# Row-wise running maxima on VectorE: one scan per image row over pairs of columns, in place of a maximum of pairs and scans over four rows

## The chip, the cores and the metric

The kernel runs on one core of one Trainium2 chip. The metric is the device time of one execution in microseconds (us), lower is better. Engines are called as in the profile: PE is TensorE, PEld its weight loads, DVE is VectorE, ACT is ScalarE, POOL is GpSimd, SP is the engine that here only issues DMAs. All data is float32.

## What is computed

The input `x` has 8 images of 32 channels and 512 x 512 pixels. Two layers follow each other. The first is a gated 1x1 convolution with an attention map of seven by seven taps; it is not touched here. The second layer, cut to what matters:

```
def layer1(x, W, b):                     # after a group normalisation of x
    x1 = cummax(x, axis=2)               # down the rows
    x2 = cummax(x, axis=2, reverse=True) # up the rows
    x3, x4 = running maxima along a row, from the left and from the right
    x_con = concatenate((x, x1, x2, x3, x4), axis=1)
    return einsum('bchw,oc->bohw', x_con, W[:, :, 0, 0]) + b
x = x + layer1(group_norm(x), W, b)
```

So each output pixel needs the value itself and four running maxima: from above, from below, from the left and from the right. The scale of the normalisation goes into the weights, so the maxima are taken of unnormalised values.

## The kernel before

The work has three stages, one after the other. **Stage A** reads `x` once for the statistics of the first normalisation. **Stage B** computes the first layer, writes its result `x1` to memory, and with it the running maximum from below (`ups`), since it goes through the rows from the last to the first. **Stage C**, the last, loads both, takes the three other maxima, multiplies by the weights and stores the output. The change is in stage C alone.

Stage C holds four images by 32 channels on the 128 partitions, so there are two sets (`g`). A set has 32 tiles of 16 rows (`STRIP`), two tiles to an iteration of the loop (`k` is 0 or 1, each with its own half of `xt` and `up`). A tile is worked on in groups of four rows (`ROWS_C`), in all 2 x 32 x 4 = 256 groups.

Each engine has its own queue, written out by hand in program order, and waits on semaphores:

- SP loads quarters of a tile of `x1` into `xt` (L739) and halves of `ups` into `up` (L745). A load waits until PE has used the same quarter of the tile before last (`y_pairs`). Each row in `xt` is 514 wide: column 0 and column 513 hold the lowest number, set once.
- DVE makes three row buffers, rings of eight rows: `down` (L932, the running maximum from above, row by row, each waiting for the row before), `right` (the maximum from the left) and `left` (from the right).
- PE multiplies row pairs: for each pair five blocks of eight matmuls (L830), in the order `xt`, `up`, `down`, `right`, `left`. It waits for `down_rows` for each pair, and for `right_rows` and `left_rows` once a group, ahead of its first pair.
- ACT takes the result out of PSUM with the bias (L792) into `yt`, and POOL stores it with four DMAs per four rows (L768). `yt` is double-buffered, and ACT waits for the store of the piece before last.

How `right` and `left` are made: `duos_of` (L941) takes the maximum of neighbouring columns, 257 pairs in each of four rows, into `duo`. One scan over all 1028 pairs gives the running maximum at the even columns (`scan_right`, L949); `scan_left` (L954) goes backwards over the same `duo` and gives the odd columns of `left`. So that a scan starts anew in each row, its step is `state = max(min(restart, state), duo)`, where the constant `restart` is the highest number except in the first place of each row, where it is the lowest. `fill_right` (L959) and `fill_left` (L965) fill in the columns between, each from one value of `xt` and the neighbouring scan result.

The order on DVE's queue in a group is: `duo`, `down` 0, `scan_right`, `down` 1, `scan_left`, `down` 2, `fill_right`, `down` 3, `fill_left`. `prepare(g)` (L900 to L920) computes the scaled weights ahead of each set; ahead of the first stand the sums (L877, L887 to L890), the filling of `restart` (L879, L883) and of the edge columns (L881), and a wait for the load of the weights `w_raw` (L892, loaded by L731).

In stage B, L553 makes the rows of `ups`, four in a row, and each waits for the one before it on the same engine.

Of the kernel before, what the change touches and what calls it, by code (L numbers as in the profile page):

```python
# [27 lines left out]
ALU = mybir.AluOpType  # L28
# [4 lines left out]
P = 128  # L33
LANES = 32
QUADS = P // LANES
STRIP = 16
# [12 lines left out]
LOWEST = -3.4028234663852886e38  # L49
HIGHEST = -LOWEST  # L50


def wait(eng, sem, value):

    if isinstance(value, int) and value <= 0:
        return
    eng.wait_ge(sem, value)  # L57
# [8 lines left out]
def build(nc, x, w_gated, w_plain, conv_b, w_att, att_b, mlp_w, mlp_b, w1, b1, same_group, eye, map_scale, y):  # L66
    B, C, H, W = x.shape
# [52 lines left out]
    with ExitStack() as ctx:  # L120
        def sb(name, shape, dt=F32, where=ctx):
            return where.enter_context(nc.sbuf_tensor(name, shape, dt))

        def sem(name):
            return ctx.enter_context(nc.semaphore(name))
# [124 lines left out]
        with ExitStack() as b:  # L250
# [20 lines left out]
            names = ("weights_loaded biased bias_set cleared w_scaled x_pair_sums pool_sums pool_maxes gate_ins gates gateds "  # L271
                     "convs_a convs_b fs_a fs_b reduced means maxes means_out maxes_out atts_a atts_b sigs_a sigs_b "
                     "products_a products_b x1s up_rows up_cleared squares").split()
            s_ = {k: sem(k) for k in names}
# [48 lines left out]
            with nc.Block() as block:  # L323
# [61 lines left out]
                def _(pool):  # L385
                    def body(img, j, u):
# [7 lines left out]
                        if got := stage(img, j, u, POOLED + 1):  # L394
                            _, _, n = got
                            v = slot(u, POOLED + 1)
                            rows = grw(xs[:, v, :])
                            pool.wait_ge(x_loaded[v], 16 * (uses(img, j, u - POOLED - 1, UNROLL) + 1))
                            wait(pool, pool_sums, n)
                            pool.tensor_tensor(pair_sum[:, :, :], rows[:, :, 0], rows[:, :, 1], ALU.add).then_inc(x_pair_sums, 1)  # L400
                            pool.wait_ge(x_pair_sums, n + 1)
                            wait(pool, gate_ins, n)
                            pairs = pair_sum[:, :, :].rearrange("p g (w d) -> p g w d", d=2)
                            pool.tensor_tensor(pool_sum[:, :, :], pairs[:, :, :, 0], pairs[:, :, :, 1], ALU.add).then_inc(pool_sums, 1)
# [271 lines left out]
        with ExitStack() as c:  # L676
            RING, PAIRS, ROWS_C = 8, 2, 4
            TILES = H // STRIP
# [6 lines left out]
            xt = sb("xt", [P, 2, STRIP, W + 2], where=c)  # L685
# [3 lines left out]

            right = sb("right", [P, RING, W + 2], where=c)  # L690
            left = sb("left", [P, RING, W + 2], where=c)
            duo = sb("duo", [P, ROWS_C * (W // 2 + 1)], where=c)
            restart = sb("restart", [P, ROWS_C * (W // 2 + 1)], where=c)
            yt = sb("yt", [P, 2, 2, PAIRS, W], where=c)

            names = ("c_weights summed sums_ready set_moments c_chain c_std c_scaled bias_mm set_ready "
                     "down_rows duos right_scans left_scans right_rows left_rows filled y_pairs y_out y_stored0 y_stored1 top_cleared").split()
            s_ = {k: sem(k) for k in names}
            (c_weights, summed, sums_ready, set_moments, c_chain, c_std, c_scaled, bias_mm, set_ready, down_rows, duos, right_scans, left_scans, right_rows, left_rows, filled, y_pairs, y_out, y_stored0, y_stored1, top_cleared) = (s_[k] for k in names)
            y_stored = (y_stored0, y_stored1)  # L700
            up_loaded = [[sem(f"up_loaded{k}_{p}") for p in range(2)] for k in range(2)]
            x1_loaded = [[sem(f"c_loaded{k}_{p}") for p in range(4)] for k in range(2)]
            QROWS, UROWS = STRIP // 4, STRIP // 2
# [21 lines left out]
            with nc.Block() as block:  # L725
# [148 lines left out]
                def _(dve):  # L874

                    for k in range(3):
                        dve.tensor_reduce(sums[:, :, k], x1_sums[:, k, :].rearrange("p (g n) -> p g n", g=SETS), AX_X,  # L877
                                          ALU.add).then_inc(summed, 1)
                    dve.memset(restart[:, :], HIGHEST).then_inc(filled, 1)  # L879
                    for k in range(2):  # L880
                        dve.memset(xt[:, k, :, 0:W + 2:W + 1], LOWEST).then_inc(filled, 1)  # L881
                    dve.wait_ge(filled, 3)
                    dve.memset(restart[:, 0::W // 2 + 1], LOWEST).then_inc(filled, 1)  # L883
                    dve.wait_ge(filled, 4)
                    dve.wait_ge(summed, 3)

                    dve.tensor_tensor(sums[:, :, 0], sums[:, :, 0], sums[:, :, 1], ALU.add).then_inc(summed, 1)  # L887
# [35 lines left out]
                    def down_row(g, i, k, n, h):  # L923

                        at = STRIP * n + h
                        ring = h % RING
                        wait(dve, y_pairs, (STRIP // 2) * n + h // 2 - RING // 2 + 1)
                        if h % QROWS == 0:
                            dve.wait_ge(x1_loaded[k][h // QROWS], 16 * ((TILES // 2) * g + i + 1))  # L929
                        if not (isinstance(at, int) and at == 0):  # L930
                            dve.wait_ge(down_rows, at)  # L931
                        dve.tensor_tensor(down[:, ring, :], xt[:, k, h, 1:W + 1], down[:, (ring - 1) % RING, :], ALU.max).then_inc(down_rows, 1)  # L932


                    def duos_of(g, i, k, n, h):

                        cols = xt[:, k, h:h + ROWS_C, :].rearrange("p r (w d) -> p r w d", d=2)
                        at = (STRIP // ROWS_C) * n + h // ROWS_C
                        wait(dve, left_scans, at)
                        dve.wait_ge(x1_loaded[k][h // QROWS], 16 * ((TILES // 2) * g + i + 1))  # L940
                        dve.tensor_tensor(duo[:, :].rearrange("p (r w) -> p r w", r=ROWS_C), cols[:, :, :, 0], cols[:, :, :, 1],  # L941
                                          ALU.max).then_inc(duos, 1)

                    def scan_right(k, n, h):
                        at, rows = (STRIP // ROWS_C) * n + h // ROWS_C, slice(h % RING, h % RING + ROWS_C)
                        wait(dve, y_pairs, (STRIP // 2) * n + h // 2 - RING // 2 + 2)
                        dve.wait_ge(duos, at + 1)  # L947
                        even = right[:, rows, :].rearrange("p r (w d) -> p (r w) d", d=2)[:, :, 0]
                        dve.tensor_tensor_scan(even, restart[:, :], duo[:, :], LOWEST, ALU.min, ALU.max).then_inc(right_scans, 1)  # L949

                    def scan_left(k, n, h):
                        at, rows = (STRIP // ROWS_C) * n + h // ROWS_C, slice(h % RING, h % RING + ROWS_C)
                        odd = left[:, rows, :].rearrange("p r (w d) -> p (r w) d", d=2)[:, :, 0]
                        dve.tensor_tensor_scan(odd[:, ::-1], restart[:, :], duo[:, ::-1], LOWEST, ALU.min, ALU.max).then_inc(left_scans, 1)  # L954

                    def fill_right(k, n, h):
                        at, rows = (STRIP // ROWS_C) * n + h // ROWS_C, slice(h % RING, h % RING + ROWS_C)
                        dve.wait_ge(right_scans, at + 1)
                        dve.tensor_tensor(right[:, rows, 1:W:2], xt[:, k, h:h + ROWS_C, 2:W + 1:2], right[:, rows, 0:W - 1:2],  # L959
                                          ALU.max).then_inc(right_rows, 1)  # L960

                    def fill_left(k, n, h):
                        at, rows = (STRIP // ROWS_C) * n + h // ROWS_C, slice(h % RING, h % RING + ROWS_C)
                        dve.wait_ge(left_scans, at + 1)
                        dve.tensor_tensor(left[:, rows, 1:W:2], xt[:, k, h:h + ROWS_C, 1:W:2], left[:, rows, 2:W + 1:2],  # L965
                                          ALU.max).then_inc(left_rows, 1)

                    def tile(g, i, k):

                        n = TILES * g + 2 * i + k  # L970
                        for h in range(0, STRIP, ROWS_C):
                            duos_of(g, i, k, n, h)
                            down_row(g, i, k, n, h)
                            scan_right(k, n, h)
                            down_row(g, i, k, n, h + 1)
                            scan_left(k, n, h)
                            down_row(g, i, k, n, h + 2)
                            fill_right(k, n, h)
                            down_row(g, i, k, n, h + 3)
                            fill_left(k, n, h)  # L980

                    def tiles_of(g, i):
                        for k in range(2):
                            tile(g, i, k)
# [73 lines left out]
```

## Time and profile before

| | |
|---|---|
| median of three runs | 7270.93 us (7250.12 to 7278.2) |
| the profiled execution, its own time | 7248.11 us |
| its span, from the first to the last instruction | 7246.6 us |
| DVE busy | 6478.4 us (89%) |
| PE busy | 5263.3 us (73%) |
| stage C | 4598 us to the end |
| mean granted clock of TensorE | 0.928 |

The durations in the rows below are of the one profiled execution. In a timeline, the first number is the start in us from the start of the span, the second how long it took in us, and "x4" says that four instructions are merged; brackets hold the idle time before it and what ended it. The duration of a DVE instruction can overlap the start of the next one. The ends of matmuls are modelled.

### The profile page before, as it was taken

To read this page: it belongs to the slowest core of one execution; us is meant where nothing else is said; L and a number is where in the kernel's file an instruction comes from. 1 tells how busy PE (TensorE), PEld (TensorE's weight loads), DVE (VectorE), ACT (ScalarE), POOL (GpSimd) and SP (SyncE) were. 2 spreads that over 40 slices of the span, in tenths; PEclk is the share of its full clock that TensorE was granted. 3 is DMA by queue.
4 is the path that set the end of the run, shared out by engine and by line. 5 is a ranking of instruction groups with operands and counts; after the bars stand their busy time and mean duration, and the time that the engine had idled before them with its cause. 6 is when DMAs were issued, how large, how long until landed. Compare 5 with 4: busy or idle time off the path is not lost. (4 is left out here: it accounts for less than half of the span.)

```text
span 7246.6 us, 191824 instructions
## 1 busy us (share of the span) xinstructions
PE 5263.3 (73%) x72024; PEld 2056.3 (28%) x72024; DVE 6478.4 (89%) x6987; ACT 2760.0 (38%) x3334; POOL 3824.9 (53%) x4116
## 2 busy tenths in 40 slices
PE   0001777777777777777777777788888888888888
PEld 0000332223233332333333322233333333333333
DVE  9998888888888888888888878799999999999999
ACT  0000555555555555555555555222222222222222
POOL 0001788888888787888888878322222222222222
PEclk9999888888888888888888889899999999999999
DMA  9996677777777887778777788898888888888886
GB/s 410 425 426 259 207 252 244 244 249 247 240 254 244 246 257 232 259 251 259 252 253 257 254 240 246 319 330 308 308 307 307 311 286 308 311 311 309 309 309 221
DMA packets 524922, 2039.32 MB, mean 281 GB/s; under 512 B 159424, under 2 KB 159808, under 8 KB 393328
## 3 DMA queue, kind: packets, MB, share of 16 engines
q1 hardware_dynamic: 339568, 1359.62, 51.3%
q0 software_dynamic: 184832, 671.50, 30.1%
q8 instruction: 480, 7.86, 0.5%
q14 instruction: 42, 0.34, 0.0%
HBM read 1208.47 MB, written 822.28 MB: 280 GB/s over the span
## 5 line engine op out<-in xcount | busy, mean ns | idle before, releaser
L605 PE MATMUL banks<-win,wa 32*32 32x512 f32 x32768 | 2470.0, 683 | 581.7 <-DMA win<-maps 390.9
L768 POOL DMA_DIRECT2D out_y<-yt x1024 | 611.0, 603 | 2041.5 <-ACT yt L792 2008.4
L615 PE MATMUL banks<-xs,w_mix_now 32*32 32x512 f32 x8192 | 1326.6, 683 | 311.6 <-DVE gated L578 196.7
L792 ACT ACTIVATE yt<-banks,st 128x512 f32<-128x512 f32 x1024 | 648.4, 684 | 1984.1 <-PE banks L830 1913.0
L615 PE MATMUL banks<-gated,w_mix_now 32*32 32x512 f32 x8192 | 1283.0, 656 | 42.6 <-issue 42.3
L432 POOL TENSOR_TENSOR fs<-fs,xs 128x2048 f32<-128x2048 f32 x256 | 1160.3, 4532 | 188.2 <-DVE ups_rows L553 185.4
L422 POOL DMA_DIRECT2D win<-maps x2048 | 1038.4, 510 | 259.3 <-DMA maps<-max_rows 138.8
L605 PEld LDWEIGHTS banks<-win,wa 32*32 32x32 f32 x32768 | 879.7, 111 | 928.9 <-issue 880.9
L442 ACT ACTIVATE banks<-banks,vecs 128x1024 f32<-128x1024 f32 x512 | 557.1, 1088 | 1376.6 <-PE banks L605 1376.4
L569 DVE TENSOR_REDUCE pool_max<-xs 128x256 f32<-128x1024 f32 x512 | 599.9, 1213 | 343.8 <-DMA xs<-in_x 343.2
L518 DVE SCALAR_TENSOR_TENSOR fs<-banks,fs 128x1024 f32<-128x1024 f32 x512 | 623.7, 1218 | 179.3 <-ACT banks L442 173.2
L553 DVE TENSOR_TENSOR ups_rows<-fs,ups_rows 128x512 f32<-128x512 f32 x1024 | 706.0, 689 | 32.8 <-POOL fs L432 6.5
L932 DVE TENSOR_TENSOR down<-xt,down 128x512 f32<-128x512 f32 x1024 | 689.1, 673 | 0.0
L830 PE MATMUL banks<-left,w_now 64*64 64x512 f32 x4096 | 553.4, 600 | 164.4 <-DVE left L965 164.4
L578 DVE SCALAR_TENSOR_TENSOR gated<-xs,shift,banks 128x1024 f32<-128x1024 f32 x512 | 631.0, 1274 | 29.8 <-ACT banks L491 29.5
L830 PE MATMUL banks<-right,w_now 64*64 64x512 f32 x4096 | 553.3, 601 | 128.1 <-DVE right L959 128.1
L210 DVE BATCH_NORM_STATS2 bn<-xa 128x6 f32<-128x512 f32 x1024 | 614.0, 677 | 18.2 <-DMA xa<-in_x 15.5
L446 ACT ACTIVATE fs<-banks,bias_now 128x1024 f32<-128x1024 f32 x512 | 568.6, 1111 | 138.7 <-PE banks L615 138.4
L400 POOL TENSOR_TENSOR pair_sum<-xs 128x1024 f32<-128x1024 f32 x256 | 608.1, 2375 | 9.4 <-DMA xs<-in_x 5.3
L391 POOL DMA_DIRECT2D xs<-in_x x256 | 145.9, 570 | 861.4 <-POOLq L163 656.9
L533 DVE TRANSPOSE_TENSOR_REDUCE map_cols<-fs 128x64 f32<-128x2048 f32 x256 | 590.3, 2306 | 0.5 <-issue 0.5
L954 DVE TENSOR_TENSOR_SCAN left<-restart,duo 128x1028 f32<-128x1028 f32 x256 | 586.2, 2290 | 0.0
(86 smaller groups left out, 6674.4 us busy)
## 6 DMA issues: line engine op xcount, KB each, us to landing
xa<-in_x SPq DMA_DIRECT2D x128, 2048.0 KB, 23.7
xs<-in_x POOLq DMA_DIRECT2D x256, 1024.0 KB, 11.2
x<-fs SPq DMA_DIRECT2D x256, 1024.0 KB, 5.1
ups<-ups_rows SPq DMA_DIRECT2D x256, 1024.0 KB, 8.6
xt<-x SPq DMA_DIRECT2D x256, 1024.0 KB, 8.3
up<-ups SPq DMA_DIRECT2D x128, 2048.0 KB, 11.6
out_y<-yt POOLq DMA_DIRECT2D x1024, 256.0 KB, 9.0
win<-maps POOLq DMA_DIRECT2D x2048, 64.0 KB, 5.3
```

Source lines behind the costliest of these rows:

```text
L210: last = dve.bn_stats(bn[:, at, A_STATS * t + k, :], xa[:, n % A_SLOTS, k * W:(k + 1) * W])
L422: pool.dma_start(win[LANES * r + tap:LANES * (r + 1):SHIFTS, k, :, HALO - tap:HALO - tap + W], rows).then_inc(win_loaded[k], 16)
L432: pool.tensor_tensor(fs[:, v, :], fs[:, v, :], xs[:, v, :], ALU.add).then_inc(x1s, 1)
L518: dve.scalar_tensor_tensor(rows, att_half[e], 1.0, rows, ALU.mult, ALU.mult, accum_out=x1_sums[:, e, bass.ds(n, 1)]).then_inc(products[e], 1)
L553: dve.tensor_tensor(dst, src, lower, ALU.max).then_inc(up_rows, 1)
L578: last = dve.scalar_tensor_tensor(rows_of(gated[:, (u - GATED) % 2, :], e), rows_of(xs[:, slot(u, GATED), :], e), shift[:, bass.ds(at, 1)] ...
L605: last = pe.matmul(banks[lanes(a), 4 + 2 * e + g, :], wa[lanes(r), h, e, :], win[lanes(r), (u - ATTEND) % 2, place, SHIFTS * h:SHIFTS * h ...
L615: last = pe.matmul(banks[lanes(a), 2 * e + g, :], w_now[lanes(a), i, :], src[lanes(a), W * (2 * g + e):W * (2 * g + e + 1)], start=(i == 0 ...
L768: pool.dma_start(y_v[bass.ds(P * g + HALF * half, HALF), j, bass.ds((STRIP // 2) * tile + PAIRS * p, PAIRS)], yt[HALF * j:HALF * (j + 1), ...
L792: act.activation(yt[:, p % 2, half, t, :], psum[2 * (pair % 4) + half][:, 0:W], ACT.Identity, bias=st[:, 6 + half:7 + half]).then_inc(y_ou ...
L830: last = pe.matmul(psum[bank + half][HALF * j:HALF * (j + 1), 0:cols], w_now[block_of, k, :], src[block_of, :], start=(k == FIRST), stop=( ...
L932: dve.tensor_tensor(down[:, ring, :], xt[:, k, h, 1:W + 1], down[:, (ring - 1) % RING, :], ALU.max).then_inc(down_rows, 1)
```

## The change

`duo` and `restart` go, with the semaphore `duos`. A row's scan takes the even and the odd columns of `xt` as its two inputs, and its step is `state = max(max(first, state), second)`. It starts from the lowest number by itself, so each row has a scan of its own, of 256 elements. `scan_right` reads the padded columns 0, 2, ... and 1, 3, ...; `scan_left` reads 513, 511, ... and 512, 510, .... The fills stay as they are, but wait for four scans. The order in a group becomes: `down` 0, `scan_right` 0, `down` 1, `scan_right` 1, and so on to 3, then `scan_left` 0, `fill_right`, `scan_left` 1, 2, 3, `fill_left`.

```diff
-            duo = sb("duo", [P, ROWS_C * (W // 2 + 1)], where=c)
-            restart = sb("restart", [P, ROWS_C * (W // 2 + 1)], where=c)
...
-                    dve.memset(restart[:, :], HIGHEST).then_inc(filled, 1)
                     for k in range(2):
                         dve.memset(xt[:, k, :, 0:W + 2:W + 1], LOWEST).then_inc(filled, 1)
-                    dve.wait_ge(filled, 3)
-                    dve.memset(restart[:, 0::W // 2 + 1], LOWEST).then_inc(filled, 1)
-                    dve.wait_ge(filled, 4)
+                    dve.wait_ge(filled, 2)
                     dve.wait_ge(summed, 3)
...
-                    def duos_of(g, i, k, n, h):
-
-                        cols = xt[:, k, h:h + ROWS_C, :].rearrange("p r (w d) -> p r w d", d=2)
-                        at = (STRIP // ROWS_C) * n + h // ROWS_C
-                        wait(dve, left_scans, at)
-                        dve.wait_ge(x1_loaded[k][h // QROWS], 16 * ((TILES // 2) * g + i + 1))
-                        dve.tensor_tensor(duo[:, :].rearrange("p (r w) -> p r w", r=ROWS_C), cols[:, :, :, 0], cols[:, :, :, 1],
-                                          ALU.max).then_inc(duos, 1)
-
-                    def scan_right(k, n, h):
-                        at, rows = (STRIP // ROWS_C) * n + h // ROWS_C, slice(h % RING, h % RING + ROWS_C)
-                        wait(dve, y_pairs, (STRIP // 2) * n + h // 2 - RING // 2 + 2)
-                        dve.wait_ge(duos, at + 1)
-                        even = right[:, rows, :].rearrange("p r (w d) -> p (r w) d", d=2)[:, :, 0]
-                        dve.tensor_tensor_scan(even, restart[:, :], duo[:, :], LOWEST, ALU.min, ALU.max).then_inc(right_scans, 1)
-
-                    def scan_left(k, n, h):
-                        at, rows = (STRIP // ROWS_C) * n + h // ROWS_C, slice(h % RING, h % RING + ROWS_C)
-                        odd = left[:, rows, :].rearrange("p r (w d) -> p (r w) d", d=2)[:, :, 0]
-                        dve.tensor_tensor_scan(odd[:, ::-1], restart[:, :], duo[:, ::-1], LOWEST, ALU.min, ALU.max).then_inc(left_scans, 1)
+                    def scan_right(k, n, h, r):
+                        if r == 0:
+                            wait(dve, y_pairs, (STRIP // 2) * n + h // 2 - RING // 2 + 2)
+                        row = xt[:, k, h + r, :]
+                        dve.tensor_tensor_scan(right[:, (h + r) % RING, 0:W:2], row[:, 0:W:2], row[:, 1:W + 1:2],
+                                               LOWEST, ALU.max, ALU.max).then_inc(right_scans, 1)
+
+                    def scan_left(k, n, h, r):
+                        row = xt[:, k, h + r, :]
+                        dve.tensor_tensor_scan(left[:, (h + r) % RING, 2:W + 2:2][:, ::-1], row[:, 3:W + 2:2][:, ::-1],
+                                               row[:, 2:W + 2:2][:, ::-1], LOWEST, ALU.max, ALU.max).then_inc(left_scans, 1)
 
                     def fill_right(k, n, h):
...
-                        dve.wait_ge(right_scans, at + 1)
+                        dve.wait_ge(right_scans, ROWS_C * (at + 1))
...
                     def fill_left(k, n, h):
...
-                        dve.wait_ge(left_scans, at + 1)
+                        dve.wait_ge(left_scans, ROWS_C * (at + 1))
...
                         for h in range(0, STRIP, ROWS_C):
-                            duos_of(g, i, k, n, h)
-                            down_row(g, i, k, n, h)
-                            scan_right(k, n, h)
-                            down_row(g, i, k, n, h + 1)
-                            scan_left(k, n, h)
-                            down_row(g, i, k, n, h + 2)
-                            fill_right(k, n, h)
-                            down_row(g, i, k, n, h + 3)
+                            for r in range(ROWS_C):
+                                down_row(g, i, k, n, h + r)
+                                scan_right(k, n, h, r)
+                            for r in range(ROWS_C):
+                                scan_left(k, n, h, r)
+                                if r == 0:
+                                    fill_right(k, n, h)
                             fill_left(k, n, h)
```

## Rows read from the trace of the kernel before

**Rows 1.** The page, part 1: busy us, share of the span, instructions

```profile
PE 5263.3 (73%) x72024; PEld 2056.3 (28%) x72024; DVE 6478.4 (89%) x6987; ACT 2760.0 (38%) x3334; POOL 3824.9 (53%) x4116
```

**Rows 2.** Windows: busy us per engine, granted clock, DMA share, GB/s; stages A and C

```profile
0.00:770.00 770.00, 61.77 (x862) 22.27 (x867) 708.53 (x1111) 37.84 (x43) 58.62 (x73) 1.00 0.88 364
...
4598.00:7246.60 2648.60, 2325.34 (x20564) 876.73 (x20564) 2619.55 (x2344) 650.11 (x1027) 610.96 (x1024) 0.99 0.86 304
```

**Rows 3.** Waits in stage C: us in total, times, longest

```profile
ACT yt L792 <- PE banks L830: 1913.0, 499, 17.8
...
PE banks L830 <- DVE left L965: 164.4, 253, 0.7
PE banks L830 <- DVE right L959: 128.1, 252, 1.9
ACT yt L792 <- DMA out_y<-yt: 71.1, 13, 6.5
...
DVE st L900 <- PE banks L816: 8.5, 2, 7.4
```

**Rows 4.** Timeline of DVE in one group of stage C

```profile
6079.30 0.69 DVE L932 TENSOR_TENSOR down<-xt,down 128x512 f32<-128x512 f32 x1
6079.90 2.30 DVE L949 TENSOR_TENSOR_SCAN right<-restart,duo 128x1028 f32<-128x1028 f32 x1
6082.11 0.67 DVE L932 TENSOR_TENSOR down<-xt,down 128x512 f32<-128x512 f32 x1
6082.70 2.30 DVE L954 TENSOR_TENSOR_SCAN left<-restart,duo 128x1028 f32<-128x1028 f32 x1
6084.91 0.67 DVE L932 TENSOR_TENSOR down<-xt,down 128x512 f32<-128x512 f32 x1
6085.49 1.23 DVE L959 TENSOR_TENSOR right<-xt,right 128x1024 f32<-128x1024 f32 x1
6086.63 0.69 DVE L932 TENSOR_TENSOR down<-xt,down 128x512 f32<-128x512 f32 x1
6087.23 1.23 DVE L965 TENSOR_TENSOR left<-xt,left 128x1024 f32<-128x1024 f32 x1
6088.36 1.23 DVE L941 TENSOR_TENSOR duo<-xt 128x1028 f32<-128x1028 f32 x1
6089.50 0.69 DVE L932 TENSOR_TENSOR down<-xt,down 128x512 f32<-128x512 f32 x1
```

**Rows 5.** Groups of DVE by form: count, busy us, mean ns, idle before

```profile
L932 DVE TENSOR_TENSOR down<-xt,down 128x512 f32<-128x512 f32 x1024 | 689.1, 673 | 0.0
...
L949 DVE TENSOR_TENSOR_SCAN right<-restart,duo 128x1028 f32<-128x1028 f32 x256 | 586.2, 2290 | 0.0
...
L965 DVE TENSOR_TENSOR left<-xt,left 128x1024 f32<-128x1024 f32 x256 | 312.1, 1219 | 0.0
```

**Rows 6.** Timeline of DVE in stage B, merged in twos, from overlapping windows

```profile
3000.15 1.41 DVE L553 TENSOR_TENSOR ups_rows<-fs,ups_rows 128x512 f32<-128x512 f32 x2
...
3000.87 1.42 DVE L553 TENSOR_TENSOR ups_rows<-fs,ups_rows 128x512 f32<-128x512 f32 x2
```

**Rows 7.** Timeline of PE in stage C

```profile
6007.00 1.09 PE L830 MATMUL banks<-left,w_now 64*64 64x512 f32 x8 [0.65 <-DVE left L965]
6007.88 1.07 PE L830 MATMUL banks<-xt,w_now 64*64 64x512 f32 x8
...
6015.46 1.09 PE L830 MATMUL banks<-right,w_now 64*64 64x512 f32 x8 [0.50 <-DVE right L959]
6017.20 1.09 PE L830 MATMUL banks<-left,w_now 64*64 64x512 f32 x8 [0.65 <-DVE left L965]
```

**Rows 8.** Chain of waits where stage C begins: start us, us

```profile
4599.35 2.58 DMA w_raw<-in_w
```

**Rows 9.** Timeline of DVE where stage C begins

```profile
4599.93 0.92 DVE L879 MEMSET restart<- 128x1028 f32 x1 [0.16 <-issue]
...
4601.38 0.16 DVE L890 TENSOR_SCALAR sums<-sums 128x2 f32<-128x2 f32 x1
```

**Rows 10.** The stores of L768: time from issue to landing

```profile
DMA to landing us min/median/max: 3.0/9.0/14.6
```

More of the change, by code:

```diff
@@ L691, in build @@
             left = sb("left", [P, RING, W + 2], where=c)
-            duo = sb("duo", [P, ROWS_C * (W // 2 + 1)], where=c)
-            restart = sb("restart", [P, ROWS_C * (W // 2 + 1)], where=c)
             yt = sb("yt", [P, 2, 2, PAIRS, W], where=c)
             names = ("c_weights summed sums_ready set_moments c_chain c_std c_scaled bias_mm set_ready "
-                     "down_rows duos right_scans left_scans right_rows left_rows filled y_pairs y_out y_stored0 y_stored1 top_cleared").split()
+                     "down_rows right_scans left_scans right_rows left_rows filled y_pairs y_out y_stored0 y_stored1 top_cleared").split()
             s_ = {k: sem(k) for k in names}
-            (c_weights, summed, sums_ready, set_moments, c_chain, c_std, c_scaled, bias_mm, set_ready, down_rows, duos, right_scans, left_scans, right_rows, left_rows, filled, y_pairs, y_out, y_stored0, y_stored1, top_cleared) = (s_[k] for k in names)
+            (c_weights, summed, sums_ready, set_moments, c_chain, c_std, c_scaled, bias_mm, set_ready, down_rows, right_scans, left_scans, right_rows, left_rows, filled, y_pairs, y_out, y_stored0, y_stored1, top_cleared) = (s_[k] for k in names)
             y_stored = (y_stored0, y_stored1)
```

## The prediction

> **What bounds the kernel now.** I read the page first, then a table of windows that splits the span into its three stages, then the waits and the timeline of the last stage. VectorE (DVE) is busy 89% of the span, more than any other engine [rows 1]. The change touches only the last stage. There the share is higher still: from 4598 us to the end, 2648.6 us, DVE is busy 2619.6 us, TensorE (PE) 2325.3 us and the DMA engines 0.86 of the time [rows 2]. The list of waits says who is late for whom: PE waits for the two DVE lines that complete `left` and `right`, about 250 times each, ScalarE waits for PE, and DVE's longest entry is 8.5 us in two pieces, when a new set of images is prepared [rows 3]. So DVE's queue sets the end of this stage, and each nanosecond taken from it in the steady loop comes off the run, as long as nothing else reaches its limit first.
>
> The timeline shows the queue's beat. One group of four image rows is nine instructions, from one `duo`-following `down` at 6079.30 us to the next at 6089.50 us: 10.20 us, with no idle time [rows 4]. The stage has 256 such groups (L949 is there 256 times, [rows 5]), 256 x 10.20 = 2611 us of its 2648.6. I take prices from one start to the next, not from durations. A duration overlaps the start behind it: the scan of 2.30 us at 6079.90 is followed at 6082.11, 2.21 us later [rows 4]. What one instruction takes of the queue is the distance between starts.
>
> **Prices per group before**, all from [rows 4]: four `down` rows 0.60 + 0.59 + 0.58 + 0.60 = 2.37 us; two scans of 1028 elements 2.21 + 2.21 = 4.42; two fills 1.14 + 1.13 = 2.27; one `duo` 1.14. Sum 10.20.
>
> **Removed: `duo` and its constant.** The 1.14 us of `duo` leave the queue entirely. The 0.92 us of filling `restart` [rows 9] go too, but I cost that at nothing. DVE has finished its opening work at 4601.38 + 0.16 = 4601.54 us [rows 9], and the next step of the chain waits for the load of `w_raw`, which lands at 4599.35 + 2.58 = 4601.93 us [rows 8]. That load hides the removal; without it about 1 us in total would be won.
>
> **Replaced: two scans of 1028 elements by eight of 256.** No row shows a short scan, so its price has to be built. Two lengths of a two-input operation are on the queue: 512 elements take 0.60 us (the `down` at 6079.30), 1028 take 1.14 us (`duo`) [rows 4]. That is 0.54/516 = 1.047 ns an element and 0.064 us fixed. A scan of 1028 takes 2.21 us. If a scan element costs two such element times, 2.094 ns, then 1028 of them are 2.153 us, and 0.057 us stay, nearly the fixed part of the other operation. That this comes out so evenly is my reason to take it. A scan of 256 is then 2.21 - 772 x 0.002094 = 0.593 us, and eight are 4.74 us. The bounds: below, no fixed part at all, 2.21 x 256/1028 = 0.550 us, eight 4.40 us. Above, the element at the plain price of 1.047 ns and all the rest fixed, 1.134 us a scan, so 1.40 us for 256 and 11.2 us for eight. The row nearest to the new instruction is the 512-element `down`, also a two-input operation, with a queue time of 0.60 us and visibly no 1.1 us start; so I stay near the lower end.
>
> Both inputs of the new scan step over every other element, and on the left side backwards. The scans of before read contiguous inputs, but write every other element, and the left one already runs backwards at the same 2.21 us. The two fills step by two on both inputs and on the output and take 1219 ns for 1024 elements, against 673 for 512 contiguous ones [rows 5]: 1.07 ns more per added element, so stepping by two costs nothing there. I add nothing for it.
>
> The Trainium skill, in Vector Engine (DVE) Microarchitecture Reference, section Measured stream behaviour on trn2, speaks against the change here: a port keeps its full rate only for runs of at least two adjacent words, and single words with a hop between them are slower. The fills' row contradicts it for a step of two, so the sum above goes by the row; what slower reads would do is the third rival.
>
> **Moved and added: the order and one wait.** `down` and `scan_right` now alternate, then come the four left scans with `fill_right` behind the first. The wait of `fill_right` for its last scan has a left scan of 0.59 us between, so it costs nothing, as the waits of `down` on `down` cost nothing now. `fill_left` is different: it waits for the instruction directly in front of it. The stage before has such a chain, where each row's maximum waits for the preceding one: starts at 3000.15 and 3000.87 us, 0.72 apart for 512 elements [rows 6], against 0.60 without the wait. So 0.12 us a group. Bounds: zero, and 0.2 if the semaphore of a scan is later than that of a maximum. Behind this wait on DVE stand the next group's rows, and PE waits for the fill; it is on the path. The instruction count per group goes from 9 to 14; I see no idle time between instructions of 0.6 us anywhere in [rows 4], so their issue costs nothing extra. No DMA is added or moved.
>
> **Sum.** 2.37 + 2.27 + 4.74 + 0.12 = 9.50 us a group, 0.70 less. Times 256: 179 us. The profiled execution took 7248.1 us (span 7246.6 and 1.5 around it), so it would be 7069 us. It lies 22.8 us under the median of the three runs, 7270.9; against that median the result is **7092 us**, 2.5% faster.
>
> **Does something else become late?** PE issues blocks of eight matmuls 0.86 us apart, ten blocks a group, 8.6 us (a block after a wait takes 0.88): a `left` block begins at 6007.00 us, the next group's `right` at 6015.46 and its `left` at 6017.20, with 0.50 and 0.65 us shown idle [rows 7]. In the new order, counted from the end of `fill_left`: PE starts `left` 0.14 us later and has nine blocks in front of the next `left`, the last of which, `right`, can start at 7.9. Its fill is done by then: 4 x (0.59 + 0.593) + 0.593 + 1.14 = 6.5, plus 0.14. So PE no longer stops for `right`, and waits about 0.7 us once a group, for `left`. The floor of 8.6 stays 0.9 us under DVE's 9.50. DVE's own waits for PE, on ring slots of eight rows, ask for the group before last, which PE ended earlier. The DMA share rises from 0.86 by 10.20/9.50 to 0.92. The stores land in 9.0 us at the median and 14.6 at most [rows 10]; ScalarE waited for them 71 us in 13 waits, and DVE never showed an idle moment behind that [rows 3].
>
> **Rivals.**
> First, **full durations**: scans that follow each other don't overlap. The scan's duration of 2.29 us [rows 5] less 1.617 gives 0.675 us for 256 elements, eight are 5.40, and the group 10.16: 10 us won, 7261 us, no difference to be measured. Against it: every pair in [rows 4] overlaps, by about 0.08 us. For it: no two scans stand back to back there, and the new order has three such places. If only those lose 0.08, it is 0.24 us a group, 61 us, and the time 7153; that is inside my range. The Trainium skill, in VectorE: DVE Perf Modes, section The DRAIN you can't avoid, says that the next operation doesn't start until the pipeline has emptied; the trace shows a start ahead of the recorded end.
>
> Second, **transfers**: if the stage's 304 GB/s at a share of 0.86 [rows 2] can't rise beyond a share of about 0.90, the rate stops at 318 GB/s; 2648.6 x 304/318 = 2532 us, 117 us won, 7154 us. For it: ScalarE's waits for the stores. Against: the first stage runs at a share of 0.88 over a window with idle DVE time in it, at 364 GB/s, and the code issues each load as soon as the same quarter of the tile before last is used up, so almost two tiles ahead.
>
> Third, **slower than before**: stepped reads hold up the scan. Place: the eight scans. Price: one more plain element time per element, three instead of two, 256 x 1.047 = 0.27 us a scan, 2.14 a group. The group is then 9.50 + 2.14 = 11.64, 1.44 over before, 369 us: 7640 us. It decides from a scan of (10.20 - 2.37 - 2.27 - 0.12)/8 = 0.68 us on, only 0.09 over my price. Against it: the fills in [rows 5]. For it: no scan with stepped inputs is in this trace. This is the outcome towards which the skill's rule on adjacent words points.
>
> **Chances.** Forecast 0.78; full durations 0.08 (within 0.5% of before); transfers 0.06 (faster); slower scans 0.08. About 0.5%, 36 us, is what a measurement here can tell from no change. So faster 0.84, same 0.08, slower 0.08. Range: the lower bound of the scan gives 0.34 us a group, 87 us, less: 7005. I begin at 7015. Upwards it takes in the back-to-back loss, the transfers, and 0.2 us for the wait: 7190. That leaves out 0.16 for the two other rivals and a little at the edges.
>
> **What the new profile would show.** Right: right and left scans of 128x256, 1024 each, with durations near 0.67 us and distances near 0.59; a group of 9.5 us; about 0.12 us between the last left scan and `fill_left` beyond the usual; PE's waits for the right fill almost gone and about 170 us for the left fill; DMA share 0.92. Wrong: a scan over 0.68 us, DVE idle behind PE or a store, or PE waits of the old size with DVE gaps.

## The result and the profile after

The changed kernel takes 7072.8 us (median of four runs, 7062.9 to 7105.7) against 7274.6 for the kernel before (four runs, one more than at first): ratio 0.9741, 95% interval 0.9717 to 0.9765 (the quotient of the two medians, 0.9723, lies inside it). The forecast was 7092 us in a range of 7015 to 7190. The profiled execution took 7071.6 us, against 7069 in the sum.

The windows by stage come first, since the change sits in one of them (columns as in [rows 2]: length, busy PE, PEld, DVE, ACT, POOL, granted clock, DMA share, GB/s):

```profile
0.00:770.00 770.00, 62.25 (x868) 22.48 (x878) 708.84 (x1111) 38.18 (x43) 59.14 (x74) 1.00 0.88 365
770.00:4598.00 3828.00, 2856.15 (x50608) 1150.79 (x50583) 3149.72 (x3533) 2070.22 (x2265) 3154.88 (x3018) 0.87 0.78 248
4598.00:7070.10 2472.10, 2265.46 (x20564) 907.91 (x20564) 2426.27 (x3623) 646.99 (x1027) 610.80 (x1024) 0.99 0.91 327
```

The DMA share of the last stage rose from 0.86 to 0.91 and its rate from 304 to 327 GB/s; the granted clock stayed at 0.99, so almost throughout at its upper level of 2.4 GHz. DVE is still busy for all but 46 us. Next, one group on DVE's queue in the timeline (start, duration), to be held against [rows 4]:

```profile
6087.28 0.69 DVE L927 TENSOR_TENSOR down<-xt,down 128x512 f32<-128x512 f32 x1
6087.88 0.68 DVE L935 TENSOR_TENSOR_SCAN right<-xt 128x256 f32<-128x256 f32 x1
6088.48 0.67 DVE L927 TENSOR_TENSOR down<-xt,down 128x512 f32<-128x512 f32 x1
6089.06 0.69 DVE L935 TENSOR_TENSOR_SCAN right<-xt 128x256 f32<-128x256 f32 x1
6089.66 0.67 DVE L927 TENSOR_TENSOR down<-xt,down 128x512 f32<-128x512 f32 x1
6090.25 0.69 DVE L935 TENSOR_TENSOR_SCAN right<-xt 128x256 f32<-128x256 f32 x1
6090.85 0.67 DVE L927 TENSOR_TENSOR down<-xt,down 128x512 f32<-128x512 f32 x1
6091.43 0.69 DVE L935 TENSOR_TENSOR_SCAN right<-xt 128x256 f32<-128x256 f32 x1
6092.03 0.67 DVE L940 TENSOR_TENSOR_SCAN left<-xt 128x256 f32<-128x256 f32 x1
6092.61 1.20 DVE L946 TENSOR_TENSOR right<-xt,right 128x1024 f32<-128x1024 f32 x1
6093.73 1.85 DVE L940 TENSOR_TENSOR_SCAN left<-xt 128x256 f32<-128x256 f32 x3
6095.61 1.23 DVE L952 TENSOR_TENSOR left<-xt,left 128x1024 f32<-128x1024 f32 x1
6096.76 0.69 DVE L927 TENSOR_TENSOR down<-xt,down 128x512 f32<-128x512 f32 x1
```

A group now takes 6096.76 - 6087.28 = 9.48 us, where it took 10.20. Read the distances between starts: four `down` rows 2.35 us, four right scans 0.60 each, the first left scan 0.58, `fill_right` 1.12, three left scans 1.88, `fill_left` 1.15. Three scans with no wait behind them are 1.77 (the covered wait, below); the other 0.11 us stand before `fill_left`, which starts 0.03 us after the scans have ended, while everything else starts ahead of its predecessor's end. 256 x (10.20 - 9.48) = 184 us. From the first sum of the last stage to the end of the span it is 7246.6 - 4598.7 = 2647.9 us before and 7070.1 - 4605.7 = 2464.4 after, 183.5 less. The span lost 176.5, because the stage began 7 us later.

Who waits for whom in the last stage (us in total, times, longest), to be held against [rows 3]:

```profile
ACT yt L790 <- PE banks L828: 1044.3, 350, 19.3
ACT yt L790 <- DMA out_y<-yt: 758.9, 132, 13.3
PE banks L828 <- DVE left L952: 165.6, 247, 1.9
...
PE banks L828 <- DVE right L946: 1.9, 1, 1.9
```

PE's wait for the right fill, 128 us before, is gone, and it stops once a group, for the left fill, 0.67 us each at the mean (165.6 us in 247 stops). New is the second line: ScalarE waited for stores 71 us before and waits 759 now. Whether that costs anything is asked below, of three kernels with fewer stores or without fills.

The cost of filling `restart` was put at nothing, as the load of `w_raw` hides it. The chain of waits of the changed kernel (start us, us) and DVE's timeline have the same picture:

```profile
4606.36 2.54 DMA w_raw<-in_w
```

```profile
4607.18 0.16 DVE L885 TENSOR_SCALAR sums<-sums 128x2 f32<-128x2 f32 x1
4609.62 0.16 DVE L895 COPY st<-banks 128x2 f32<-128x2 f32 x1 [2.28 <-PE banks L814]
```

DVE is done at 4607.34 us, the weights are there at 4608.90, and the next step follows that. The gap in front of this step (L895, L900 before) grew from 1.10 us to 2.28: the microsecond saved was spent waiting. From the first sum to this step it is 3.95 us before (4598.69 to 4602.64) and 3.92 after.

### The profile page after: what moved, and what is told of

It reads as the page before. It is cut to its first block and busy times, and to the rows that moved or that the text cites. A ratio compares the mean times of both kernels' runs of the same rounds, so it can differ in the third digit from the quotient of the medians.

```text
span 7070.1 us, 192779 instructions
## 1 busy us (share of the span) xinstructions
PE 5183.9 (73%) x72024; PEld 2081.2 (29%) x72024; DVE 6284.8 (89%) x8265; ACT 2755.4 (39%) x3334; POOL 3824.8 (54%) x4116
## 5 line engine op out<-in xcount | busy, mean ns | idle before, releaser
L615 PE MATMUL banks<-gated,w_mix_now 32*32 32x512 f32 x8192 | 1266.7, 653 | 53.5 <-issue 53.4
L935 DVE TENSOR_TENSOR_SCAN right<-xt 128x256 f32<-128x256 f32 x1024 | 702.3, 686 | 0.0
L828 PE MATMUL banks<-left,w_now 64*64 64x512 f32 x4096 | 553.3, 600 | 165.6 <-DVE left L952 165.6
L940 DVE TENSOR_TENSOR_SCAN left<-xt 128x256 f32<-128x256 f32 x1024 | 645.3, 674 | 0.0
```

Source lines behind the costliest of these rows:

```text
L615: last = pe.matmul(banks[lanes(a), 2 * e + g, :], w_now[lanes(a), i, :], src[lanes(a), W * (2 * g + e):W * (2 * g + e + 1)], start=(i == 0 ...
L935: dve.tensor_tensor_scan(right[:, (h + r) % RING, 0:W:2], row[:, 0:W:2], row[:, 1:W + 1:2], LOWEST, ALU.max, ALU.max).then_inc(right_scans, 1)
L940: dve.tensor_tensor_scan(left[:, (h + r) % RING, 2:W + 2:2][:, ::-1], row[:, 3:W + 2:2][:, ::-1], row[:, 2:W + 2:2][:, ::-1], LOWEST, ALU. ...
```

## The experiments

Stages A and B are the same in all kernels, but the last one's start lay anywhere between 4559 and 4619 us in the profiles. So single kernels are compared by the group and by the span of the last stage, from its first sum on DVE to the end; the ratios are of whole executions against the kernel before on the same chip.

**Short scans, pairs kept** (e2_duo_row_scans). The kernel before, each scan cut into four:

```diff
-                        even = right[:, rows, :].rearrange("p r (w d) -> p (r w) d", d=2)[:, :, 0]
-                        dve.tensor_tensor_scan(even, restart[:, :], duo[:, :], LOWEST, ALU.min, ALU.max).then_inc(right_scans, 1)
+                        for r in range(ROWS_C):
+                            of = slice(r * (W // 2 + 1), (r + 1) * (W // 2 + 1))
+                            dve.tensor_tensor_scan(right[:, (h + r) % RING, 0:W + 1:2], restart[:, of], duo[:, of], LOWEST, ALU.min, ALU.max).then_inc(right_scans, 1)
```

and the left scan alike, with the fills' and `duo`'s waits counting four scans.

> The kernel before, with the maximum of pairs and the constant kept, but each scan cut into four, one a row, of 257 pairs, in the old order. My theory: a scan costs 0.057 us fixed and 2.094 ns a pair, so six more scans a group cost 6 x 0.057 = 0.34 us: a group of 10.54 us, 88 us over before, about 7336 us for the profiled execution. Rival one, rows in scans of their own are what made the change faster: below 7248 us. Rival two, scans back to back pay their full duration of 0.675 us: 0.08 us more for each of six, a group of 11.0 us, about 7455 us.

Ratio 1.0116 (1.0098 to 1.0134), so slower than before. Its timeline on DVE:

```profile
6081.09 0.70 DVE L932 TENSOR_TENSOR down<-xt,down 128x512 f32<-128x512 f32 x1
6081.69 2.46 DVE L950 TENSOR_TENSOR_SCAN right<-restart,duo 128x257 f32<-128x257 f32 x4
6084.04 0.68 DVE L932 TENSOR_TENSOR down<-xt,down 128x512 f32<-128x512 f32 x1
...
6091.58 0.70 DVE L932 TENSOR_TENSOR down<-xt,down 128x512 f32<-128x512 f32 x1
```

A group takes 10.49 us. Four scans of 257 take 2.35 us, 0.588 each, back to back, against 2.21 for one of 1028. So the fixed part is (4 x 0.588 - 2.21)/3 = 0.047 us, and an element costs 2.10 ns. Rival one (rows in scans of their own are the gain) falls, and so does rival two (full durations): these scans are recorded with 0.704 us at the mean and yet start 0.588 us apart. Cutting the scans is a loss of 0.29 us a group; the change pays it back through `duo`.

**Two inputs, long scans** (e3_long_two_input_scans). The other half of the change alone:

```diff
-                        row = xt[:, k, h + r, :]
-                        dve.tensor_tensor_scan(right[:, (h + r) % RING, 0:W:2], row[:, 0:W:2], row[:, 1:W + 1:2],
-                                               LOWEST, ALU.max, ALU.max).then_inc(right_scans, 1)
+                        to, four = (v.rearrange("p r (w d) -> p (r w) d", d=2) for v in (right[:, h % RING:h % RING + ROWS_C, :], xt[:, k, h:h + ROWS_C, :]))
+                        dve.tensor_tensor_scan(to[:, :, 0], four[:, :, 0], four[:, :, 1],
+                                               LOWEST, ALU.max, ALU.max).then_inc(right_scans, 1)
```

> The changed kernel with its two-input scans over four rows at once, 1028 pairs each, in the order of the kernel before. Left out: the restart at the beginning of each row, so a running maximum goes on from row to row. My theory: it is the group of before without the maximum of pairs, 10.20 - 1.14 = 9.06 us, the profiled execution about 113 us under the changed kernel, 6960 us; PE's floor of 8.6 us is not reached. Rival, transfers: a DMA share over about 0.92 can't be had; the group then stays at 9.3 to 9.5 us, DVE shows idle time behind PE, PE behind ScalarE, ScalarE behind the stores.

Ratio 0.9617 (0.9596 to 0.9637). The last stage is 2357.1 us, 107 under the changed kernel.

```profile
6079.33 2.45 DVE L934 TENSOR_TENSOR_SCAN right<-xt 128x1028 f32<-128x1028 f32 x1
6081.54 0.83 DVE L927 TENSOR_TENSOR down<-xt,down 128x512 f32<-128x512 f32 x1
...
6088.39 2.45 DVE L934 TENSOR_TENSOR_SCAN right<-xt 128x1028 f32<-128x1028 f32 x1
```

9.06 us a group, as worked out. A scan over 1028 pairs with two stepped inputs from `xt` takes the same 2.21 us as one over `duo` and the constant. The rival of this run, transfers, falls: two windows of the stage show DVE busy throughout while the kernel draws 353 and 348 GB/s (columns as in [rows 2]).

```profile
4640.00:5700.00 1060.00, 1032.00 (x9376) 414.48 (x9372) 1060.00 (x937) 294.50 (x468) 280.17 (x468) 1.00 0.95 353
5950.00:6800.00 850.00, 826.89 (x7508) 331.86 (x7504) 850.00 (x751) 232.52 (x372) 225.08 (x376) 1.00 0.94 348
```

**Contiguous inputs** (e4_contiguous_scan_inputs). The prediction's third rival, slower than before, had its place in the stepped reads. Here the inputs of the right scan, and the left one alike, are halves of the row; the output still steps by two.

```diff
-                        dve.tensor_tensor_scan(right[:, (h + r) % RING, 0:W:2], row[:, 0:W:2], row[:, 1:W + 1:2],
+                        dve.tensor_tensor_scan(right[:, (h + r) % RING, 0:W:2], row[:, 0:W // 2], row[:, W // 2:W],
```

> The changed kernel with both inputs of every scan contiguous, the first and the second half of the row instead of its even and odd columns. So other columns are paired, and the running maxima are of the wrong pairs. My theory: stepping by two costs nothing, the scans keep 686 and 674 ns and 0.60 and 0.59 us from start to start, and the time stays within 10 us of 7072. Rival: part of the short scan's price is the stepped reading; the durations then fall, by up to 0.06 us, and the time by up to 120 us.

This kernel ran once, 7066.0 us, so it has no ratio. Its groups (mean ns behind the busy time), and the starts of two groups on DVE's queue:

```profile
L935 DVE TENSOR_TENSOR_SCAN right<-xt 128x256 f32<-128x256 f32 x1024 | 702.6, 686 | 0.0
...
L940 DVE TENSOR_TENSOR_SCAN left<-xt 128x256 f32<-128x256 f32 x1024 | 645.1, 673 | 0.0
```

```profile
6081.74 0.69 DVE L927 TENSOR_TENSOR down<-xt,down 128x512 f32<-128x512 f32 x1
...
6091.22 0.69 DVE L927 TENSOR_TENSOR down<-xt,down 128x512 f32<-128x512 f32 x1
```

The durations are 686 and 673 ns, against 686 and 674 with stepped inputs. By the starts, which count, the group is 9.48 us in both, and the stage 2464.5 us against 2464.4. Reading its inputs in steps of two words costs a scan nothing here.

**The wait in front of the left fill**, taken away (e1_cover_wait) and doubled (e8_chained_left_scans):

```diff
                             for r in range(ROWS_C):
-                                down_row(g, i, k, n, h + r)
+                                if r < ROWS_C - 1:
+                                    down_row(g, i, k, n, h + r)
                                 scan_right(k, n, h, r)
...
+                            down_row(g, i, k, n, h + ROWS_C - 1)
                             fill_left(k, n, h)
```

> The changed kernel, with the last down row of each group moved from in front of the last right scan to between the last left scan and the left fill. My theory: the left fill's wait for the instruction in front of it costs 0.10 to 0.12 us of DVE's queue a group, and the moved row covers it. The group goes from 9.49 to about 9.38 us, the profiled execution from 7071.6 to about 7043 us; about 0.4% less than the changed kernel, ratio to before near 0.970. PE's wait for the left fill falls by the same 0.11 us each. Rival: since ScalarE already waits 759 us for stores in the changed kernel, the stage is held by transfers and nothing is gained: 9.49 us a group stays and DVE shows idle time.

```diff
                         row = xt[:, k, h + r, :]
+                        if r > 0:
+                            dve.wait_ge(left_scans, ROWS_C * ((STRIP // ROWS_C) * n + h // ROWS_C) + r)
                         dve.tensor_tensor_scan(left[:, (h + r) % RING, 2:W + 2:2][:, ::-1], row[:, 3:W + 2:2][:, ::-1],
```

> The changed kernel, with each left scan after the first waiting for the left scan before it. It adds two waits for the instruction directly in front (the second scan's is covered by the fill between). My theory: each costs 0.11 us of the queue, the group goes from 9.49 to 9.71 us and the profiled execution to about 7071 + 56 = 7127 us. Rival: the 0.11 us measured at the left fill belong to the change of operation from scan to maximum and not to the wait; then nothing is added.

Covered: ratio 0.9713 (0.9696 to 0.9731); the stage 2427.4 us, 37 less. Chained: ratio 0.9843 (0.9816 to 0.9870); the stage 2538.5 us, 74 more. The covered wait's timeline, then the chained one's:

```profile
6087.53 1.85 DVE L940 TENSOR_TENSOR_SCAN left<-xt 128x256 f32<-128x256 f32 x3
6089.30 0.67 DVE L927 TENSOR_TENSOR down<-xt,down 128x512 f32<-128x512 f32 x1
6089.88 1.22 DVE L952 TENSOR_TENSOR left<-xt,left 128x1024 f32<-128x1024 f32 x1
```

```profile
6087.63 2.15 DVE L942 TENSOR_TENSOR_SCAN left<-xt 128x256 f32<-128x256 f32 x3
6089.81 1.23 DVE L954 TENSOR_TENSOR left<-xt,left 128x1024 f32<-128x1024 f32 x1
```

Three left scans to the next start: 1.77 us without a wait, 1.88 with one (the changed kernel), 2.18 with three. The first wait is 0.11 us, the two others 0.15 each; the latter were expected at 0.11. With the wait covered a group is 9.34 us, 0.14 less, of which 0.11 are the wait; the remaining 0.03 lie in the starts around the moved row and weren't separated. PE's wait for the left fill fell with it, from 165.6 to 131.6 us. The chained group is 9.77 us, where 9.71 was expected. Both rivals fall: the covered kernel isn't held at 9.48 us by transfers, and the chained waits do add time.

**Do the stores hold anything?** (e6_half_stores, e5_no_fills, e7_no_fills_half_stores)

```diff
-                        for j in range(2):
+                        for j in range(1):
                             for half in range(2):
                                 pool.dma_start(y_v[bass.ds(P * g + HALF * half, HALF), j,
```

> The changed kernel with two of the four stores of each piece left out, those of the odd rows, so half of the output isn't written. It tests whether ScalarE's 759 us of waiting for stores costs the changed kernel anything. My theory: nothing, DVE has no idle time behind it: the wait falls below 50 us, a group stays at 9.49 us, the time within 15 us of 7072. Rival: the stores already hold part of the stage, and the time falls by 30 us or more.

Ratio 0.9748 (0.9716 to 0.9780), the changed kernel's. The stage is 2466.9 us.

```profile
PE banks L828 <- DVE left L952: 168.0, 250, 1.9
...
ACT yt L790 <- DMA out_y<-yt: 10.2, 2, 5.2
```

ScalarE's 759 us of waiting fell to 10, and the time stayed. In the changed kernel this wait is slack, since PE waits for DVE behind it. Then the room below DVE:

```diff
-                                if r == 0:
-                                    fill_right(k, n, h)
-                            fill_left(k, n, h)
...
-                                    pe.wait_ge(right_rows, (STRIP // ROWS_C) * n + h // ROWS_C + 1)
+                                    pe.wait_ge(right_scans, ROWS_C * ((STRIP // ROWS_C) * n + h // ROWS_C + 1))
```

with the same for `left`, and both buffers set once at the start of the stage.

> The changed kernel without both fills: the odd columns of right and the columns between in left keep a constant set once, and PE waits for the scans instead. Left out: half of the two running maxima along a row. It asks what is late next. My theory: DVE needs 9.49 - 1.12 - 1.15 - 0.11 = 7.11 us a group, so PE's ten blocks of 0.86 us set 8.6 us if transfers allow it: 228 us under the changed kernel, about 6845 us. Rival, transfers: 327 GB/s over 9.49 us is 3.1 MB a group, in 8.6 us that would be 361 GB/s; if the most that the stage can have is 349 GB/s, seen so far with four-row scans, a group takes 8.9 us, and the time is about 6920 us, with PE waiting behind ScalarE and the stores.

> The kernel without fills and with half of the stores left out: both omissions together. If transfers hold the kernel without fills, this one falls to PE's floor of 8.6 us a group, about 6845 us, and is faster than the kernel without fills by what the transfers cost it. If PE already holds that one, the two are equal within 15 us.

Without fills the ratio is 0.9495 (0.9473 to 0.9516) and the stage 2290.9 us; with half of the stores gone too, 0.9421 (0.9402 to 0.9440) and 2241.5 us. The first of the two:

```profile
ACT yt L790 <- DMA out_y<-yt: 1480.9, 237, 12.8
...
DVE right L937 <- PE banks L828: 396.8, 247, 3.5
...
PE banks L828 <- ACT yt L790: 33.9, 36, 3.2
```

```profile
4640.00:5700.00 1060.00, 1050.43 (x9752) 561.33 (x9748) 872.14 (x1463) 297.19 (x487) 291.13 (x488) 1.00 1.01 365
5950.00:6800.00 850.00, 830.46 (x7676) 353.96 (x7672) 685.96 (x1151) 232.35 (x384) 229.01 (x384) 1.00 0.97 355
```

And a `left` block of PE in two groups that follow each other, in the kernel with half of the stores gone too:

```profile
6087.27 1.20 PE L828 MATMUL banks<-left,w_now 64*64 64x512 f32 x8
...
6095.86 1.21 PE L828 MATMUL banks<-left,w_now 64*64 64x512 f32 x8
```

Without fills DVE waits for PE, and PE stops 36 times behind ScalarE and the stores. The DMA engines are busy all the time in the first window (a share of 1.01 is to be read as full) and 0.97 in the second, at 365 and 355 GB/s. Half of the stores less take 49 us off the last stage; 33.9 us of it stand in the list as PE's stops, the rest isn't traced. The time without fills met neither the expected 8.6 us a group nor the rival's 8.9, it lies between. With half of the stores gone PE's blocks run without a stop, 8.59 us a group. So the stores do hold this stage when DVE's work is short enough: at 365 and 355 GB/s they did, with the long scans at 353 and 348 they did not, and the changed kernel draws 339 and 332 in the same windows. Where between the limit lies, no run shows.

**A faster version, beside the changed kernel on one chip.** The changed kernel again (e9), the covered wait again (e10), and with both fills in one instruction on top (e11):

```diff
-            right = sb("right", [P, RING, W + 2], where=c)
-            left = sb("left", [P, RING, W + 2], where=c)
+            sides = sb("sides", [P, 2, RING, W + 2], where=c)
+            right, left = sides[:, 0], sides[:, 1]
...
+                        own = bass.AP(own.tensor, own.offset, [list(own.ap[0]), [RING * (W + 2) + 2, 2]] + [list(d) for d in own.ap[1:]])
+                        near = bass.AP(near.tensor, near.offset, [list(near.ap[0]), [-1, 2]] + [list(d) for d in near.ap[1:]])
+                        dve.tensor_tensor(sides[:, :, rows, 1:W:2], near, own, ALU.max).then_inc(right_rows, 1)
```

> The changed kernel itself, unedited, as the side to compare the next two with on one chip. A group of 9.49 us and a ratio to before near 0.974.

> The kernel in which a down row covers the wait of the left fill, once more, beside the changed kernel on the same chip. A group of 9.34 us, 37 us under the changed kernel in the last stage, so a ratio to before about 0.005 lower than the changed kernel's. If the difference in the ratios is under 0.003, the 37 us seen in one profile are not a gain that can be relied on.

> On top of the covered wait, both fills of a group are one instruction over 2048 elements, behind the last scan and a down row. My theory: one instruction's fixed part of about 0.05 us goes, the group takes 9.29 us, 13 us under the covered wait, a ratio lower by 0.002, at the edge of what can be measured; PE gets right and left together and waits for them once a group, about 0.5 us. Rival: PE loses its early right block, and waits over 0.9 us a group while DVE stays ahead of it; then DVE shows idle time and nothing is gained.

| | median us | ratio (95%) | last stage us |
|---|---|---|---|
| changed kernel | 7042.2 | 0.9735 (0.9704 to 0.9766) | 2464.0 |
| covered wait | 7001.5 | 0.9681 (0.9651 to 0.9711) | 2427.5 |
| one fill | 6992.1 | 0.9655 (0.9626 to 0.9684) | 2411.9 |

```profile
6086.63 2.49 DVE L947 TENSOR_TENSOR sides<-xt,sides 128x2048 f32<-128x2048 f32 x1
6088.84 0.88 DVE L924 TENSOR_TENSOR down<-xt,down 128x512 f32<-128x512 f32 x1
```

The covered wait's 37 us in the last stage repeat to within 0.5 us, and its ratio is 0.0054 lower; all six of its executions (6994.5 to 7024.8 us) lie below all six of the changed kernel (7033.2 to 7070.1). The single fill takes 2.21 us where two took 2.25, the group 9.27, the stage 15.6 us less; the ratios of these two alone would not separate them, their intervals overlap. PE waits 0.46 us once a group, so the rival of a lost early block falls. By its median and its last stage the single fill is the fastest kernel seen here that leaves nothing out.

## Why the prediction was right

**The bound.** That DVE's queue sets the last stage, group by group, held: 0.72 us less a group came out as 183.5 us of stage, 256 x 0.72 = 184.

**The short scan.** It was put at 0.593 us, from the assumption that a scan element costs two plain element times. Eight scans were to be 4.74 us; in the changed kernel they are 2.40 + 0.58 + 1.77 = 4.75. The short scans over pairs give the fixed part and the slope apart, 0.047 us and 2.10 ns, against 0.057 and 2.094 in the working. By these two figures a scan of 256 is 0.585 us and eight are 4.68. The changed kernel's right scans stand at 0.60 each between `down` rows, and two of them in a row take 1.18 in the kernel with the covered wait (6084.65 to 6085.83 us), so a price moves by 0.01 or 0.02 us with its neighbours. That 4.74 and 4.75 agree so closely is in part luck; the 0.07 us between 4.68 and 4.75 are 17 us of the stage. Three left scans in a row, 1.77 us to the next start where the wait is covered, settle the first rival: they start 0.59 us apart, and the full duration of 0.67 is not paid.

**Stepped reads.** They were taken as free, from the fills' row, and the contiguous inputs confirm it; with that the third rival falls. The Trainium skill's rule in Vector Engine (DVE) Microarchitecture Reference, section Measured stream behaviour on trn2, by which single words with a hop between them slow a port, is not borne out for a step of two words: neither in the scans (686 ns and a group of 9.48 us either way) nor in the fills. No scan or fill here has a larger step to try it on.

**The removed maximum** was worth its 1.14 us: the long two-input scans without it made the group 9.06.

**The wait.** It was priced at 0.12 us from another pair of instructions, and 0.11 was measured. Its size depends on the two: 0.15 between two scans.

**The constant** cost nothing, as said, thanks to the `w_raw` load.

**The other engines.** One stop of PE a group, about 170 us in all for the left fill: 165.6. DMA share 0.92: 0.91. What the prediction did not foresee is ScalarE's wait for stores, 71 to 759 us. It named those waits as the case for the transfers rival, and treated them as harmless without a size; half of the stores removed showed that they are harmless in the changed kernel. The rival's ceiling of a share of 0.90 was also wrong: the changed kernel had 0.91 over the stage, and the kernel without fills 0.97 and more.

**The total.** The sum said 7069 us and the profiled execution took 7071.6, but part of that is chance: the groups gave 5 us more than the 179 forecast (the `down` rows 2.35 for 2.37 us; the fills together are the 2.27 of before, `fill_right` 0.02 shorter and `fill_left` 0.02 longer), and the last stage began 7 us later. Against the median the forecast of 7092 is 19 us above the 7072.8 measured, under the spread of the runs: the profiled execution of before lay 22.8 us under its median, that of after 1.2.

## What to carry to other kernels

Where one engine's queue is full, price it by the distance between starts, split each operation into a fixed part and an element price from two lengths, and count instructions against elements: six more fixed parts cost 0.29 us a group here, one pass over 1028 elements less saved 1.14. The Trainium skill, in VectorE: DVE Perf Modes, section The TRN2 errata, advises operands of 512 elements or more, since each instruction pays a fixed part; the fixed part is real, 0.047 us, yet scans of 256 were right because they let a whole pass go. If an independent instruction can stand between a waiting one and the one that it waits for, put it there: that alone gave 37 us. And a long line in the list of waits counts only if the wait behind it goes through to the full engine.

## What the runs showed of the hardware

The recorded duration of a DVE instruction can drift within one execution while its price stays. In the kernel with long two-input scans, the groups of L934 in 4700 to 4900 us and in 6500 to 6600 us:

```profile
L934 DVE TENSOR_TENSOR_SCAN right<-xt 128x1028 f32<-128x1028 f32 x23 | 52.9, 2298 | 0.0
```

```profile
L934 DVE TENSOR_TENSOR_SCAN right<-xt 128x1028 f32<-128x1028 f32 x11 | 27.5, 2500 | 0.0
```

```profile
6505.22 2.50 DVE L934 TENSOR_TENSOR_SCAN right<-xt 128x1028 f32<-128x1028 f32 x1
6507.43 0.87 DVE L927 TENSOR_TENSOR down<-xt,down 128x512 f32<-128x512 f32 x1
```

The mean grows from 2298 to 2500 ns, while the distance to the next start is still 2.21 us (6505.22 to 6507.43), as in [rows 4]. The `down` rows show the same: in the kernel with one fill their mean goes from 672 ns (4700 to 4800 us) to 920 (6500 to 6600), and in the first run of the covered wait from 671 to 710 in the same windows, with 733 between; in the second run of that same kernel it stays between 658 and 666. In the changed kernel, where DVE stops for a moment in each group, it stays at 671 to 672. The kernel before has no such stop and grows only from 668 to 678. So neither the kernel nor the missing stop explains it by itself, and what makes the records grow was not found. The queue's beat shows nothing of it.
